# Routed slots that gather and scatter their own rows, from lists written to DRAM

### What does this kernel compute?

```python
h = rmsnorm(layernorm(x)) * gamma
q, kv, a = split(h @ w_qkva.T, 3);  a = sigmoid(a)
x = x + q * scan(a_t * state + kv_t, along the sequence)
z = layernorm(x)                                   # 4096 rows of 256
logits = z @ router_w.T                            # 7 experts
top_vals, top_idx = top_k(logits, 2); top_w = softmax(top_vals)
expert_e(z) = (silu(z @ w_gate[e]) * (z @ w_up[e])) @ w_down[e]
out = x + sum_k top_w[k] * expert_{top_idx[k]}(z) + shared_expert(z)
```

### What was edited?

Before, z's rows went to `sorted_rows` by 64 indirect DMAs. Now 64 indirect DMAs write each row's number (4 bytes) into `row_list` in DRAM; the list is read back whole, VectorE turns it into two index tables, and each routed slot then has four indirect DMAs: two gather its rows from z into `x_stage`, and two scatter its results to `expert_rows`, which now lie in the order of the tokens. From `x_stage` SyncE writes the rows to `sorted_rows` and reads them back in the transposable order as before. The zero fill is gone, the last 8 slots fetch results by plain DMAs, and the first 8 slots' loops are unrolled. The shared weights at the end are loaded and split once rather than twice.

```diff
 # SyncE
-            sp.wait_ge(scat, 16 * TOP * TILES)
+            sp.wait_ge(list_out, 16 * TOP * TILES)
+            sp.dma_start(rows_i[:, 1, :], list_v).then_inc(list_in, 16)
+            put_x(0, 0, 16 * ST)
             with sp.Fori(0, ROUTED // 2 - 1) as i:
-                for u in range(2):
-                    load_x(i * 2 + (SA + u), i * 2 + u, sorted_dram, u)
-                    load_expert(i * 2 + (u + 1), i * 2 + (u + 2))
+                load_sorted(i * 2, 0, i * 16 + 16)
+                put_x(i * 2 + 1, 1, i * (16 * ST) + 16 * ST)
+                load_expert(i * 2 + 1, i * 2 + 2)
+                load_sorted(i * 2 + 1, 1, i * 16 + 16)
+                put_x(i * 2 + 2, 0, i * (16 * ST) + 32 * ST)
+                load_expert(i * 2 + 2, i * 2 + 3)
...
+            def put_x(r, par, nth):
+                sp.wait_ge(gath[par], nth)
+                sp.dma_start(rows_of(sorted_dram, r), x_stage[:, par, :, :]).then_inc(x_put[par], 16)
+            def load_sorted(r, par, nth):
+                sp.wait_ge(x_put[par], nth)
+                for a in range(NBK):
+                    sp.dma_start(x_rows[a * BK:(a + 1) * BK, par, :, :], piece_of(sorted_dram, r, SLOT, a)
+                                 ).then_inc(x_ld[par], 16)
...
+            y_of = y_dram[0:TOP * N].rearrange("(k t p) d -> t p k d", k=TOP, p=P)
+            def load_got(j, u):
+                for p in range(2 * ST):
+                    r = u * 2 * ST + p
+                    sp.dma_start(got[:, r, :, :], y_of[bass.ds(place_of(j, p), 1)].rearrange(
+                        "a p k d -> p (a k) d")).then_inc(got_in[r], 16)
 # GpSimd
-            for t in range(TILES):
-                for k in range(TOP):
+            for k in range(TOP):
+                for t in range(TILES):
                     pool.indirect_dma_start(
-                        sorted_dram, bass.IndirectOffsetOnAxis(ap=pos[:, k, t:t + 1], axis=0),
-                        z_all[:, t, :], None, bounds_check=ROUTED * SLOT - 1).then_inc(scat, 16)
+                        list_dram, bass.IndirectOffsetOnAxis(ap=pos[:, k, t:t + 1], axis=0),
+                        token[:, k, t:t + 1], None, bounds_check=ROUTED * SLOT - 1).then_inc(list_out, 16)
+            def gather_x(r, par, put):
+                pool.wait_ge(xT_psum, SA + r + 1)
+                if put is not None:
+                    pool.wait_ge(x_put[par], put)
+                for t in range(ST):
+                    pool.indirect_dma_start(
+                        x_stage[:, par, t, :], None, z_dram,
+                        bass.IndirectOffsetOnAxis(ap=idx_x[:, r * ST + t:r * ST + t + 1], axis=0),
+                        bounds_check=N - 1).then_inc(gath[par], 16)
+            def scatter_y(r, par):
+                if r >= 1:
+                    pool.wait_ge(y_out[1 - par], 16 * ST * ((r - 1) // 2 + 1))
+                    pool.sem_inc(y_free, 1)
+                pool.wait_ge(down_free, SA + r + 2)
+                for t in range(ST):
+                    pool.indirect_dma_start(
+                        y_dram, bass.IndirectOffsetOnAxis(ap=idx_y[:, r * ST + t:r * ST + t + 1], axis=0),
+                        y_rows[:, par, t, :], None, bounds_check=TOP * N + ROUTED * SLOT - 1).then_inc(y_out[par], 16)
+            pool.wait_ge(listed, 1)
+            gather_x(0, 0, None)
+            gather_x(1, 1, None)
             split_lo(0, 1, 1)
+            gather_x(2, 0, 16)
             split_lo(2, 1, 1)
             split_lo(0, 2, 0)
-            with pool.Fori(0, ROUTED // 2) as i:
-                for u in range(2):
-                    split_lo(2, i * 2 + (u + 2), u)
-                    split_lo(0, i * 2 + (u + 3), 1 - u)
+            for r in range(ROUTED):
+                if r >= 1:
+                    scatter_y(r - 1, (r - 1) % 2)
+                split_lo(2, r + 2, r % 2)
+                if r + 3 < ROUTED:
+                    gather_x(r + 3, (r + 3) % 2, 16 * ((r + 1) // 2 + 1))
+                if r + 3 <= ROUTED + 1:
+                    split_lo(0, r + 3, 1 - r % 2)
+            scatter_y(ROUTED - 1, (ROUTED - 1) % 2)
 # ScalarE
-            act.wait_ge(scat, 16 * TOP * TILES)
             def first_weights(k):
+                act.wait_ge(listed, 1)
                 for half in range(2):
                     round_w(k, 1, 32, half)
...
-                    act.wait_ge(y_out[u], r)
+                    act.wait_ge(y_free, r)
                     act.activation(y_rows[:, u, :, :], ps[:, 4:6, 0:D], ACT.Copy
                                    ).then_inc(down_free, 1)
-                    act.wait_ge(down_free, n + 2)
-                    act.dma_start(rows_of(y_dram, n - SA), y_rows[:, u, :, :]).then_inc(y_out[u], 16)
 # VectorE
+            def take_lists():
+                dve.wait_ge(list_in, 16)
+                step(dve.tensor_copy(rows_f[:, 0, :], rows_i[:, 1, :]))
+                step(dve.tensor_copy(idx_y[:, :], rows_f[:, 0, :]))
+                step(dve.tensor_scalar(rows_f[:, 1, :], rows_f[:, 0, :], float(N), -float(N),
+                                       ALU.is_ge, ALU.mult))
+                step(dve.tensor_tensor(rows_f[:, 1, :], rows_f[:, 1, :], rows_f[:, 0, :], ALU.add))
+                step(dve.tensor_scalar(rows_f[:, 1, :], rows_f[:, 1, :], float(N - 1), None, ALU.min))
+                dve.tensor_copy(idx_x[:, :], rows_f[:, 1, :]).then_inc(listed, 1)
...
-            dve.wait_ge(scat, 16 * TOP * TILES)
-            slot(SA - 1, 1, (R0 + 1) * LD, up=2, shared=(SA - 1) * ST,
-                 between={1: lambda: split_lo(1, 1, 1)})
+            take_lists()
+            slot(SA - 1, 1, (R0 + 1) * LD, up=2, shared=(SA - 1) * ST, between={1: lambda: split_lo(1, 1, 1)})
```

More of the change, by code:

```diff
@@ L42, in preln_scan_moe_kernel @@
     THR = N // SLOT
-    ZEROS = 8
+    COLS = ROUTED * ST
     PAIRS = JH // 2
@@ L51, in preln_scan_moe_kernel @@
     sorted_dram = nc.dram_tensor("sorted_rows", [ROUTED * SLOT, D], F32).ap()
-    y_dram = nc.dram_tensor("expert_rows", [ROUTED * SLOT, D], F32).ap()
+    list_dram = nc.dram_tensor("row_list", [ROUTED * SLOT, 1], I32).ap()
+    y_dram = nc.dram_tensor("expert_rows", [TOP * N + ROUTED * SLOT, D], F32).ap()
     BK = 32
@@ L85, in preln_scan_moe_kernel @@
         resid = sb("resid", [P, TILES, D])
-        raw, raw_at = place("raw", [P, 3, WPART])
+        raw = sb("raw", [P, 3, WPART])
         w_hi, w_lo, w_at = [], [], []
@@ L98, in preln_scan_moe_kernel @@
         x_rows, rows_at = place("x_rows", [P, 2, SLOT // BK, KD * BK])
-        y_rows = sb("y_rows", [P, 2, ST, D])
+        y_rows, y_at = place("y_rows", [P, 2, ST, D])
         silu = sb("silu", [P, 2, 2, SLOT])
-        h32_early = sb("h32_early", [P, 2, 2, SLOT])
+        x_stage = sb("x_stage", [P, 2, ST, D])
+        h32_early = sb("h32_early", [P, 2, 2, SLOT], at=y_at)
         z_all = sb("z_all", [P, TILES, D], at=w_at[1])
@@ L128, in preln_scan_moe_kernel @@
         owner_c = sb("owner_c", [1, ROUTED, E], at=hT_at + 8 * KD * CH + 2048)
+        rows_i = sb("rows_i", [P, 2, COLS], I32, at=w_at[1])
+        rows_f = sb("rows_f", [P, 2, COLS], at=w_at[1] + 8 * COLS)
+        pos = sb("pos", [P, TOP, TILES], I32, at=w_at[1] + 16 * COLS)
+        token = sb("token", [P, TOP, TILES], I32, at=w_at[1] + 16 * COLS + 8 * TILES)
         GR = 8
-        got = sb("got", [P, GR, TOP, D], at=raw_at)
-        assert GR * TOP * D <= 2 * WPART
+        got = sb("got", [P, GR, TOP, D], at=w_at[0])
         ident = sb("ident", [P, P])
@@ L136, in preln_scan_moe_kernel @@
         ones = sb("ones", [P, P])
-        zeros = sb("zeros", [P, D])
+        count_i = sb("count_i", [P, P + 1], I32, at=w_at[0])
+        count_f = sb("count_f", [P, P])
+        lane = sb("lane", [P, 1])
         eps = sb("eps", [P, CT])
@@ L172, in preln_scan_moe_kernel @@
         pos_f = sb("pos_f", [P, TILES])
-        pos = sb("pos", [P, TOP, TILES], I32)
+        pos_i = sb("pos_i", [P, TILES], I32)
+        idx_x = sb("idx_x", [P, COLS], I32)
+        idx_y = sb("idx_y", [P, COLS], I32)
         owner_f = sb("owner_f", [1, ROUTED])
@@ L215, in preln_scan_moe_kernel @@
         lg_ready = sem("lg_ready")
-        zeros_made = sem("zeros_made")
-        zero_in = sem("zero_in")
+        default_made = sem("default_made")
+        default_in = sem("default_in")
+        list_out = sem("list_out")
+        list_in = sem("list_in")
+        listed = sem("listed")
         hot = sem("hot")
@@ L222, in preln_scan_moe_kernel @@
         routed = sem("routed")
-        scat = sem("scat")
+        y_free = sem("y_free")
+        gath = [sem("gath0"), sem("gath1")]
+        x_put = [sem("x_put0"), sem("x_put1")]
         x_ld = [sem("x_ld0"), sem("x_ld1")]
@@ L288, in store_z @@
                 sp.dma_start(z_v[g], z_all[:, g * CT:(g + 1) * CT, :]).then_inc(z_out[g], 16)
[L291 to L300, removed]
             for g in range(NC - 1):
@@ L310, in _ @@
                                  ).then_inc(z_ld, 16)
-                if g < NC - 2:
```

(98 more changed lines are left out.)

6 lines of the change are left out of this document (1 added, 5 removed).

### What does the profiler show before the change?

How to read it: one execution, slowest core, us unless ns; L and a number is a source line. 1 busy time by engine, 2 the same in 40 slices (tenths; PEclk the granted TensorE clock), 3 DMA queues, 4 the chain that set the end, 5 groups by cost and what they waited for, 6 DMA issues and landing times.

```text
span 1069.4 us, 22367 instructions
## 1 busy us (share of the span) xinstructions
PE 1042.6 (97%) x8365; PEld 1025.1 (96%) x8365; DVE 618.5 (58%) x1012; ACT 586.7 (55%) x856; POOL 552.5 (52%) x282
## 2 busy tenths in 40 slices
PE   6999999998899999999999999999999999999998
PEld 5788999998899999999999999999999999999998
DVE  6997674446555554545554555545555555575655
ACT  3555433235566666666666666666666666623232
POOL 2226117775455555555555555555555555677350
PEclk9999999999899999999999999999999999999999
DMA  8766306323767667685767666676767676535341
GB/s 299 222 183 196 115 26 232 112 101 125 226 189 226 198 214 220 192 240 181 249 186 241 188 225 201 210 229 184 239 188 242 194 234 191 169 110 149 85 119 42
DMA packets 167944, 197.17 MB, mean 184 GB/s; under 512 B 78825, under 2 KB 153330, under 8 KB 157426
## 3 DMA queue, kind: packets, MB, share of 16 engines
q1 hardware_dynamic: 150640, 169.37, 51.8%
q0 software_dynamic: 6144, 16.79, 5.1%
q10 hardware_dynamic: 11138, 10.76, 2.9%
HBM read 160.18 MB, written 36.70 MB: 184 GB/s over the span
## 4 chain that ended last, share of the span: by engine, by line
PE 86%; DVE 6%; issue 2%; ACT 2%; POOL 2%; DMA 1%; DVEq 0%; POOLq 0%; ACTq 0%
PE ps L762 54%; PE ps L778 26%; PE ps L681 3%; DVE y_sb L890 2%; POOL w_lo L427 1%; PE ps L667 1%; DVE w_lo L1046 1%; ACT w_hi L556 1%; DVE hT_lo L850 1%; DVE resid L1037 1%; PE ps L692 1%; DVE stats L830 1%; DVE ps L1059 1%; DMA resid<-in_L_attn_x_dram 0%; ACT z_all L490 0%
## 5 line engine op out<-in xcount | busy, mean ns | idle before, releaser
L427 POOL TENSOR_TENSOR w_lo<-raw,w_hi 128x2048 fp32r<-128x2048 f32 x83 | 396.2, 4774 | 320.5 <-ACT w_hi L556 312.3
L762 PE MATMUL ps<-xs_hi,w_hi 128*128 128x256 f32 x1728 | 491.2, 284 | 9.5 <-DVE ps L1059 8.8
L762 PE MATMUL ps<-xs_lo,w_hi 128*128 128x256 f32 x1728 | 490.4, 284 | 0.0
L762 PE MATMUL ps<-xs_hi,w_lo 128*128 128x256 f32 x1728 | 490.2, 284 | 0.0
L762 PEld LDWEIGHTS ps<-xs_hi,w_hi 128*128 128x128 f32 x1728 | 333.1, 193 | 10.3 <-DVE ps L1059 9.2
L762 PEld LDWEIGHTS ps<-xs_lo,w_hi 128*128 128x128 f32 x1728 | 333.2, 193 | 0.0
L762 PEld LDWEIGHTS ps<-xs_hi,w_lo 128*128 128x128 f32 x1728 | 333.2, 193 | 0.0
L1059 DVE TENSOR_TENSOR ps<-ps,silu 128x512 f32<-128x512 f32 x208 | 145.5, 699 | 207.3 <-ACT silu L566 197.8
L566 ACT ACTIVATE silu<-ps 128x512 f32<-128x512 f32 x216 | 128.4, 594 | 218.4 <-PE ps L762 218.2
L778 PE MATMUL ps<-w_hi,h_hi 128*128 128x256 f32 x864 | 244.9, 283 | 1.0 <-DVE h_lo L1064 0.9
L778 PE MATMUL ps<-w_lo,h_hi 128*128 128x256 f32 x864 | 244.5, 283 | 0.0
(11 more groups left out here) (114 smaller groups left out, 600.6 us busy)
## 6 DMA issues: line engine op xcount, KB each, us to landing
raw<-in_L_ffn_w_up_dram SPq DMA_DIRECT2D x38, 1024.0 KB, 5.5
raw<-in_L_ffn_w_gate_dram SPq DMA_DIRECT2D x38, 1024.0 KB, 5.8
raw<-in_L_ffn_w_down_dram SPq DMA_DIRECT2D x38, 1024.0 KB, 5.6
x_rows<-sorted_rows SPq DMA_DIRECT2D x152, 64.0 KB
expert_rows<-y_rows ACTq DMA_DIRECT2D x38, 256.0 KB, 5.9
sorted_rows<-zeros SPq DMA_DIRECT2D x4, 1280.0 KB, 5.7
sorted_rows<-zeros SPq DMA_DIRECT2D x4, 1152.0 KB, 5.5
resid<-in_L_attn_x_dram SPq DMA_DIRECT2D x8, 512.0 KB, 6.8
```

The lines of the kernel that those rows point to most:

```text
L427: pool.tensor_tensor(w_lo[buf][:, k, :], raw[:, k, :], w_hi[buf][:, k, :].bitcast(F32), ALU.subtract).then_inc(wlo_ready[k], 1)
L762: last = pe.matmul(o, w[:, part, at[kd]:at[kd] + P], xx[:, u, kd, :], start=i == 0, stop=i == len(terms) - 1)
```

### How fast was the old version?

| what | value |
|---|---|
| time, median of 3 | 1070.31 us (1069.95 to 1071.03) |
| the profiled execution: time, span | 1071.19 us, 1069.4 us |
| TensorE busy | 1042.6 us, 97%, 8365 matmuls |
| GpSimd busy | 552.5 us, 52% |
| VectorE, ScalarE busy | 618.5 us, 586.7 us |
| mean granted clock of TensorE | 0.995 |
| TensorE busy from 170 to 330 us | 152.39 of 160 us |
| TensorE busy from 330 to 860 us | 530.00 of 530 us |
| TensorE busy from 860 to 1000 us | 137.83 of 140 us |
| longest wait of TensorE from 225 to 300 us, from 915 to 1069 us | 6.6 us, 2.2 us |
| DMA share from 330 to 860 us | 0.68 to 0.70 |
| weights `raw` 1 MB, median from issue to landing | 5.5 to 5.8 us |
| `expert_rows` 256 KB, median from issue to landing | 5.9 us |

### Did it help?

The kernel needs nearly the same time, 0.35% more.

The changed kernel takes 1075.11 us (median of 20 runs, 1069.89 to 1076.28); the kernel before takes 1070.39 us (20 runs, 1069.95 to 1071.22). The ratio of the changed kernel to the one before is 1.0035, with a 95% interval of 1.0026 to 1.0045. The times of the changed kernel are not one heap: 4 of the 20 lie between 1069.9 and 1070.8 us, 16 between 1073.8 and 1076.3 us, and none in between. The median and the ratio describe that mixture (the ratio is that of the mean times; the medians stand at 1.0044). The first trace was taken in an execution of 1069.7 us (lower group), and a second one, of the same kernel run again, in an execution of 1074.97 us (upper group).

What follows compares the result with a forecast made beforehand. TensorE was taken to bound the kernel, so its waits count: 1070.3 + 10 (passage to the routed slots) - 2 (end) = 1078.3 us. Predicted 1078 us, range 1067 to 1090, with 0.77 for slower by over 0.2%.

Steps and rivals of the forecast that it cites:

- +10 for the passage: From shared to routed slots: a late start and steps in series turn slot 8's rows near 262 us, 10 us later.
- -2 for the end: Near the first mix: the 64 gathers leave GpSimd, so TensorE's wait of 2.2 us should go; 2 us gained.
- the collision of splits: Slot 7: VectorE's two-piece split, slow because GpSimd splits at the same time; kept at 9.32 us in the sum.
- The failed step: the length of the chain: Before slot 8: list read, six VectorE operations, two gathers, write and read back in series; turn 10 us later.
- the pace: The 64 indirect DMAs into the list: same pace expected as before, one every 1.28 us, starting about 2 us later.
- the split of 9.32 us: VectorE's weight split in slot 7, at 260.24 us before; TensorE resumed at 271.25 us; expected about 10 us later.
- the strongest other way: Slot 7: GpSimd's gathers move the splits apart, some 7 us back, passage only 5 us longer: 1066 us; faster 0.16.
- The 1.2 us to spare: Routed slots: two indirect DMAs, 2.6 us, fit each GpSimd gap of 3.78 and 3.95 us; steady state stays hidden.
- The wait of 2.2 us: TensorE's wait near the first mix at the end, expected to go as the 64 gathers leave GpSimd.

### Why the direction was right and the size was not

**The main cause.** The changed kernel is slower because its passage from the shared to the routed slots has become a serial chain that TensorE waits for: the list has landed at 243.9 us, and the rows of the first routed slot (slot 8) are turned (transposed by VectorE) only at 258.6 us, after a read of the list (1.67 us), six small operations, two gathers, a write (2.58 us) and a read back; before, they were turned at 251.95 us. With the list taken up before slot 6 (half of it left out) and GpSimd's third split ordered behind VectorE's, the changed kernel took 1063.66 us; with the chain in place and the same order it took 1070.66 us. So the chain costs about 7.0 us. This pair differs in the chain and in what goes with the half list: 32 writes fewer, a gather that reads one row of z again and again for the entries left out, and a fetch at the end that reads one result instead of two. The traces of the pair say where the time lies: between 230 and 300 us TensorE does 536 matmuls without the chain and 487 with it, 49 or 5.9 us at 0.120 us each, of the 6.1 us by which the spans differ (1061.2 and 1067.3 us). At the end of the kernel some time comes back: that same 1063.66 us stands against 1066.57 us for the kernel before with the same order of splits, 2.9 us.

**The sum, made again.** The forecast was 1078 us: +10 for the passage, -2 for the end. With the collision of splits taken out of both kernels it is 1070.66 against 1066.57 us, +4.1 us, which is +7.0 - 2.9. The collision costs the kernel before 3.7 us (1070.29 against 1066.57 us), and the changed kernel 4.5 us at its median (1075.11 against 1070.66 us). That makes 4.1 + 4.5 - 3.7 = 4.9 us, where 4.7 us were measured (1070.39 to 1075.11 us). The terms are differences between the same few medians, so that they add up is no proof of them; it shows which term of the forecast was off: the passage by 3.0 us (7.0 for 10), the end by 0.9 us (2.9 for 2), and the collision, which the forecast let stand as it was (0), by 0.8 us the other way.

**The failed step: the length of the chain.** The mechanism was right, and the term of 10 us for the passage was too large: the prediction put the turn of slot 8's rows 10 us later, near 262 us, and it came 6.6 us later, at 258.58 us, at a cost of about 7.0 us. Part of that is the addition. From the last of the 64 indirect DMAs (237.8 us, taken 2 us later, and 2.9 us to land) its own links come to 237.8 + 2 + 2.9 + 2.9 + 1.5 + 5.5 + 3 + 4 = 259.6 us, so 2.4 of the 10 us have no link behind them.

The rest is the size of the links, most of which ran shorter: the read of the list 1.67 us instead of 2.9, both gathers from issue to landing 4.2 us (247.97 to 252.18) instead of 5.5, the write 2.58 us instead of 3, the read back 3.7 us from the end of the write (254.79) to 258.5 instead of 4. The 2.9 us for the read was the median of indirect DMAs of 128 KB, which says little of a plain read of 38 KB; the DMA engines were all but idle then (a share of 0.04 from 244 to 248 us). For the gathers, 2.6 us to issue two and 2.9 us to land count the second one's issue twice: it started 1.37 us after the first and landed 2.84 us after its own start. Against that, 0.9 us lay between the last small operation and the first gather, and the list itself had landed at 243.9 us instead of 242.7: it started 1.5 us later and not 2 (158.5 against 157.0 us), but the pace was not the same, as was forecast, and cost 2.4 us (1.32 against 1.28 us for each indirect DMA, seven of them 0.33 us longer beside a VectorE operation with both inputs in SBUF).

TensorE's waits of 2.23, 0.61 and 3.85 us come to 6.7 us. Of these 0.9 us are not new, since the kernel before waits 0.87 us at the same place, but after the longest the granted clock is 0.50 from 260 to 264 us, which costs more.

**What was said of the split of 9.32 us.** The prediction let it move as it was, about 10 us later, and named as the strongest other way that the new gathers move VectorE's and GpSimd's splits apart. Both happened, in different executions of one kernel. The pieces need 1.22 us each; in an execution of 1074.97 us they took 9.33 us together and in one of 1069.7 us 4.98 us. VectorE's second piece starts at 270.7 or 271.2 us and GpSimd's third split at 271.31 or 270.70 us, so about half a microsecond decides who stands behind whom, and with it over 4 us. Two runs show that this is the cause of the two groups of times: with the third split left out, and with it kept but made to wait for VectorE's, 20 runs in all lay between 1068.90 and 1071.84 us. What moves the third split was only read from the two traces: the gate weights were there 9.7 us after issue in the short execution, 8.4 us in the long one. It was not shown that the new gathers do this, as the prediction's other way had it. The splits came apart in 4 of 20 executions, and in none of five when the kernel was run again, and so a single trace misled here: the profiled execution of the changed kernel, 1069.7 us, was faster than any of the 20 of the kernel before measured with it, though the kernel is slower.

The Trainium skill, "SBUF — State Buffer", section "SBUF: two separate sides", calls the port pair that VectorE and GpSimd share an exclusive lock: whichever starts first, of a GpSimd instruction that reads SBUF and a VectorE one with two SBUF inputs, keeps it for the whole instruction. The traces of the splits agree: a piece of 1.22 us took 5.53 us when a GpSimd split had started half a microsecond before it, and a split of 4.6 us took 5.07 us when it had started 0.6 us after a piece. They also show that VectorE can lose twice in a row: 8.93 us for one piece when two of GpSimd's splits came with no gap between them, where it got in with a gap of 0.28 us in the kernel before (3.87 us).

**The routed slots were judged right.** That the four indirect DMAs of each slot fit into GpSimd's gaps held: 4419 matmuls between 330 and 860 us before and after, while GpSimd's busy time there went from 293.62 to 419 us and the DMA share from 0.69 to 0.75. The 1.2 us to spare that were forecast measure 1.29 and 1.43 us in the slot looked at.

**The end gave 4.0 us in the trace, not 2.** The wait of 2.2 us went, as forecast, but it was not the 64 gathers as such that had caused it. VectorE's mixing operation, 0.48 us by itself, took 5.59 us and ended 0.3 us after a GpSimd split, as these rows of the kernel before show (start, us, engine, line, count, idle before):

```profile
939.56 5.59 DVE L1037 SCALAR_TENSOR_TENSOR resid<-got,mix_w,resid 128x256 f32 x1 [0.65 <-DMA got<-expert_rows,pos]
940.22 4.63 POOL L427 TENSOR_TENSOR w_lo<-raw,w_hi 128x2048 fp32r<-128x2048 f32 x1
```

The mixing operation is recorded as begun 0.66 us before the split. So by this row the one that starts first does not always keep the ports; the last of eight gathers ended at 940.20 us, right before the split, and whether it held VectorE until then isn't shown (two mixing operations at 938.03 us took 0.87 us together beside another gather). The wait took the granted clock with it, to a mean of 0.78 from 948 to 952 us. The changed kernel splits the shared weights at the end only once, so in the trace of 1069.7 us no split of GpSimd starts after 917.5 us (before, one at 940.2 us), and it has neither the wait nor the low clock (1.00 throughout). Its gathers are gone from GpSimd too, and no run separates the two. Thus 33 matmuls more fit in from 860 to 1000 us (1169 against 1136), 4.0 us at 0.120 us each. The comparison of times says 2.9 us, from medians of five and four runs (1065.63 to 1067.03 and 1063.20 to 1064.14 us); the spans of the two traces differ by 4.1 us (1065.3 and 1061.2).

**The zero fill.** That its removal gives nothing fits the traces, though no run removes it alone: from 0 to 170 us the DMA share fell from 0.58 to 0.40, and TensorE did 1017 or 1013 matmuls instead of 1015.

### What carries over to other kernels?

When a bulk move is replaced by a list that is looked up later, count the round trips between the last entry and the first use, and add the links up anew before giving the sum. The work in the steady loop was free here, the single passage into it was not. Where VectorE and GpSimd both do two-operand work on SBUF, look for an instruction that takes far longer than its siblings and ask what the other engine was doing; one wait that fixes the order, and removes no work, was worth 3.7 us in the kernel before. When times fall in two groups, take a trace of each before naming a cause.

### What did the runs show of the hardware that was not expected?

- The order in which VectorE and GpSimd reach SBUF was decided within about half a microsecond here and cost over 4 us: two VectorE pieces took 4.98 or 9.33 us in executions of one and the same kernel, and one piece alone 8.93 us behind two GpSimd splits without a gap.
- An indirect DMA of 128 rows takes GpSimd 972 ns with 4 bytes a row and 973 ns with 1 KB a row. The bytes made no difference to the engine; the number of rows was 128 each time. When it started 0.23 to 0.25 us after a VectorE operation with both inputs in SBUF had begun (seven of the 64), it took 1.29 to 1.31 us.
- A wait of TensorE of 3.2 to 7.4 us was accompanied or followed by some us at half clock, 1.2 GHz (0.50 from 260 to 264 us after 3.85 us of waiting in the changed kernel, 0.50 from 276 to 280 us before and after the end of a wait of 6.30 us). After waits of 2.2 to 2.4 us it fell in some executions (0.57 from 248 to 252 us after 2.33 us) and not in others (1.00 after 2.23 us). A part of what a wait costs thus comes after it.
